# Cross-attention, two-token attention and mixture of experts on one core: the first expert's weight pair loaded earlier, its first matmuls in the first tile's period, two set-up folds in the second

## The chip, the cores and the metric

One core of one Trainium2 chip runs the whole program. The metric is the device time of one execution in microseconds. Before the change it was 219.65 us, the median of three runs from 219.12 to 220.10 us.

## The reference

`x` is 2 x 1024 x 256 in float32. The kernel computes, with all widths 256:

```
x  = x + xattn(layernorm(x), ctx)            # 77 context rows, one head, relu(x W), softmax
h  = layernorm(x)
y1 = ln1(h + mha(h))                         # 4 heads; attention over the leading axis, of length 2
y2 = ln2(y1 + moe(y1))                       # 8 experts, top 1, capacity 256
x  = x + y2
moe: h = disp @ w1[e] + b1[e];  y = h @ w2[e] + b2[e]     # no nonlinearity between them
```

Since nothing stands between the two layers of an expert, the kernel multiplies the weights first: w12[e] = w1[e] @ w2[e] is 256 x 256, and the bias becomes b1[e] @ w2[e] + b2[e].

## The kernel before, in words

The tokens are worked in 8 tiles (NJ) of 128 positions, each with both entries of the leading axis (L = 2), in feature-major (`x_ft`) and token-major form (`x_sb`). All five engines run programs written out by hand over periods k = 0 to 9. In period k, TensorE does the scores and the attended rows of tile k (`scores`, `probs_transposes`, `attended`), the attention of tile k-1 (`h_transposes`, `query`, `value`, `gate_and_key_bias`, `key_value_diff`, `o_transposes`, `out_projection`), the router places of tile k-2, and the projection of tile k+1 (`x1_rep`). VectorE does the matching softmax, norms, attention products and routing, ScalarE copies PSUM to SBUF and does exp and tanh, GpSimd does the reciprocal roots, some adds and the scatter of routed rows to `slot_rows` in HBM. When all tiles are scattered, the experts' rows come back, are multiplied by w12, normed, and scattered to the output.

**w12 units.** The weight product of the 8 experts is 128 matmuls ("units") of 128 x 128 by 128 x 256 (L881), 16 to an expert, 8 accumulating in each half of the bank `AC`. They have no tile to wait for, and lie in three gaps of each period: gap 0 after `attended`, gap 1 after `x1_rep`, gap 2 between `o_transposes` and `out_projection`. The table `UNITS` (L31) gives their number for each period and gap. Unit numbers run on, so `gap` (L942) derives expert, half and slice. ScalarE's `w12_copies` and the places of the bias sums follow from the same table: `b12_sums(e)` (L885, 16 records of narrow matmuls) goes into gap 1 of a period once 16(e+1) units are done, at most one in a period, and VectorE's `b12_add(e)` follows it.

**Waits between the engines.** `x1_rep(k+1)` writes the PSUM bank `TB` that `residual(k)` on VectorE reads (L529), so it waits for `s_xres`. `o_transposes(k-1)` waits for the last step of `mixed` (L568). `h_transposes(k)` waits for `normed(k)` (L539). `normed` on VectorE waits for `rstd("h", k)` on GpSimd. After that, GpSimd's `kept_rows(k)` (L259) adds a row of constants to the residual; for k = 0 it waits for the load of `rows`.

**Weights.** `ring` has two buffers of w1 and w2 of one expert, 2 MB each. The sync engine (SP) issues all weight and token loads in one queue in a fixed order (L178 to L204): `wx`, tile 0, a wait for tile 0, `wnat`, `win`, tile 1, `wo`, `rows`, tiles 2 and 3, a wait for `win`, the first ring buffer, `b1`, `b2`, a wait for `rows`, the second ring buffer, a wait for the first, tiles 4 to 7. Later loads (`load_w`, L205) wait for the units and the bias sum that free the buffer.

**Set-up folds.** Two of the constant folds need weights. `wo_gate_setup` (L924, 8 records of 8 columns) multiplies the out-projection by the router's weights; `setup_out_gate` on VectorE (L663) copies the result into `wo_sb`. `bias_setup` (L933, 4 records of 264 columns and 4 of 8) then multiplies the value bias by that; `setup_bo2` on VectorE (L667) writes `bo2`, for which GpSimd's `biased_h(0)` waits. In the kernel before, TensorE does the first fold after `attended(0)` and the second after `x1_rep(1)`, ahead of `h_transposes(0)`.

```
for k in range(NJ + 2):
    ...
            h_transposes(k - 1)
    ...
            attended(k)
        if k == 0:
            wo_gate_setup()
        gap(k, 0)
    ...
            x1_rep(k + 1)
        finished = gap(k, 1)
```

Of the kernel before, what the change touches and what calls it, by code (L numbers as in the profile page):

```python
# [13 lines left out]
L, D, NJ, E, H, HD, S2, FT = 2, 256, 8, 8, 4, 64, 77, 8  # L14
# [13 lines left out]
R_BO, R_G1, R_BE1, R_G2, R_BE2 = range(5)  # L28


UNITS = [(0, 0, 0), (4, 6, 2), (4, 6, 2), (4, 4, 4), (4, 6, 2), (4, 6, 2), (4, 6, 2), (4, 4, 4), (4, 8, 4), (8, 4, 16)]  # L31

# [1 line left out]
def block_kernel(nc, x_tok, x_fm, wx, ctx_fm, ctx_nat, mask, win, wnat, wo, cols, rows_in, b1t, w12in, b2, cst_in, out, xdisp):  # L36
    with ExitStack() as ctx:
# [21 lines left out]
        ring = sb("ring", [P, 2, 2, FT, D])  # L59
# [116 lines left out]
        @block.sync  # L176
        def _(sp):
            sp.dma_start(wx_sb[:, :, :], wx).then_inc(s_wx, 16)  # L178
            sp.dma_start(x_ft[:, 0], x_fm[:, 0]).then_inc(s_xf[0], 16)
            sp.dma_start(x_sb[:, 0], x_tok[:, 0]).then_inc(s_xt[0], 16)  # L180
            sp.wait_ge(s_xf[0], 16)
            sp.dma_start(wn_sb, wnat).then_inc(s_wn, 16)
            sp.dma_start(win_sb[:, :, 0:3 * D], win).then_inc(s_win, 16)
            sp.dma_start(x_ft[:, 1], x_fm[:, 1]).then_inc(s_xf[1], 16)
            sp.dma_start(x_sb[:, 1], x_tok[:, 1]).then_inc(s_xt[1], 16)
            sp.dma_start(wo_sb[:, :, 0:D], wo).then_inc(s_wo, 16)
            sp.dma_start(rows[:, :, :].rearrange("p r d -> p (r d)"), rows_in.partition_broadcast(P)).then_inc(s_rows, 16)
            sp.dma_start(x_ft[:, 2:4], x_fm[:, 2:4]).then_inc(s_xf[2], 16)
            sp.dma_start(x_sb[:, 2:4], x_tok[:, 2:4]).then_inc(s_xt[2], 16)
            sp.wait_ge(s_win, 16)  # L190
            sp.dma_start(ring[:, 0].rearrange("p w t d -> p (w t d)"), w12in[0]).then_inc(s_w[0], 16)
            sp.dma_start(b1c[:, :, :].rearrange("p t e -> p (t e)"), b1t).then_inc(s_b1, 16)
            sp.wait_ge(s_zb, 1)
            sp.dma_start(b12p[0:32, :, :].rearrange("p e d -> p (e d)"), b2.partition_broadcast(32)).then_inc(s_b2, 16)
            sp.wait_ge(s_rows, 16)
            sp.dma_start(ring[:, 1].rearrange("p w t d -> p (w t d)"), w12in[1]).then_inc(s_w[1], 16)
            sp.wait_ge(s_w[0], 16)
            sp.dma_start(x_ft[:, 4:NJ], x_fm[:, 4:NJ]).then_inc(s_xf[3], 16)
            sp.dma_start(x_sb[:, 4:NJ], x_tok[:, 4:NJ]).then_inc(s_xt[3], 16)
            sp.wait_ge(s_zero, 1)  # L200
            sp.wait_ge(s_w[1], 16)
            for e in range(E):
                sp.dma_start(xdisp[e * CAP:(e + 1) * CAP].rearrange("(p r) d -> p (r d)", p=P), zero).then_inc(s_zd, 16)

            def load_w(e):  # L205
                sp.wait_ge(s_w12p, e - 1)
                sp.wait_ge(s_bp, e - 1)
                sp.dma_start(ring[:, e % 2].rearrange("p w t d -> p (w t d)"), w12in[e]).then_inc(s_w[e % 2], 16)

            def store_base(j):  # L210
                sp.wait_ge(s_based, j + 1)
                sp.dma_start(out_t[:, :, j], x_sb[:, j]).then_inc(s_bst, 16)

            load_w(2)
            load_w(3)
            store_base(0)
            store_base(1)
            load_w(4)
            store_base(2)
            load_w(5)  # L220
            store_base(3)
            store_base(4)
            load_w(6)
            store_base(5)
            load_w(7)
            store_base(6)
            sp.wait_ge(s_scat, 16 * T)
            for e in range(E):
                if e == 3:
                    sp.wait_ge(s_bp, E)  # L230
                if e == 0:
                    sp.dma_start(slots[:, e, :, 0:D], xe_rows[:, e, :, 0:D]).then_inc(s_xe[e], 16)
                    sp.dma_start(slots[:, e, :, D:DW], xe_rows[:, e, :, D:DW]).then_inc(s_xe0, 16)
                else:
                    sp.dma_start(slots[:, e], xe_rows[:, e]).then_inc(s_xe[e], 16)
                if e == 3:
                    store_base(7)
            sp.wait_ge(s_out, 16 * 2 * E)
# [259 lines left out]
        def _(dve):  # L498
# [164 lines left out]
            def setup_out_gate():  # L663
                dve.wait_ge(s_wgp, 1)
                dve.tensor_copy(wo_sb[:, :, D:GC], PP[:, 1, 48:64].rearrange("p (c e) -> p c e", c=2)).then_inc(s_woG, 1)
# [8 lines left out]
            for k in range(NJ + 2):  # L674
                if k >= 2:
                    projected_r(k - 2)
                if 1 <= k <= NJ:
                    diff(k - 1)
                if k < NJ:
                    shift_max(k)  # L680
                if k >= 2:
                    stats_y(k - 2)
                    gained_y(k - 2)
                if k + 1 < NJ:
                    stats_x(k + 1)
                if k >= 2:
                    nlogits(k - 2)
                    choose(k - 2)
                    normed_y(k - 2)
                if k == 0:  # L690
                    setup_gate()
                if k < NJ:
                    residual(k)
                if k == 0:
                    setup_out_gate()
                if 1 <= k <= NJ:
                    scored(k - 1)
                if 1 <= k <= NJ:
                    mixed(k - 1)
                if k >= 2:  # L700
                    route(k - 2)
                done = (sum(sum(u) for u in UNITS[:k]) + sum(UNITS[k][:2])) // 16
                if 1 <= k <= NJ and added < min(done, E - 3):
                    if added == 0:
                        dve.wait_ge(s_b2, 16)
                    b12_add(added)
                    added += 1
                if k < NJ:
                    normed(k)
                if k == 0:  # L710
                    setup_bo2()
                if k == NJ:
                    b12_add(E - 3)
                if k >= 2:
                    stats_b(k - 2)
# [64 lines left out]
        def _(pe):  # L780
# [183 lines left out]
            for k in range(NJ + 2):  # L964
                if 1 <= k <= NJ:
                    h_transposes(k - 1)
                if k < NJ:
                    if k == 0:
                        pe.wait_ge(s_x2n, 1)
                    scores(k)  # L970
                if 1 <= k <= NJ:
                    if k == 1:
                        pe.wait_ge(s_win, 16)
                        pe.wait_ge(s_kM, 1)
                    query(k - 1)
                    value(k - 1)
                    gate_and_key_bias(k - 1)
                if k == 0:
                    pe.wait_ge(s_cst, 16)
                    pe.wait_ge(s_ctxn, 16)  # L980
                    router_setup()
                if k < NJ:
                    probs_transposes(k)
                if 1 <= k <= NJ:
                    key_value_diff(k - 1)
                if k < NJ:
                    attended(k)
                if k == 0:
                    wo_gate_setup()
                gap(k, 0)  # L990
                if k == NJ + 1:
                    for e in range(2):
                        bias(e)
                if k >= 2:
                    router_places(k - 2)
                if k + 1 < NJ:
                    x1_rep(k + 1)
                finished = gap(k, 1)
                if 1 <= k <= NJ and done_b < min(finished, E - 3):
                    if k >= 2:  # L1000
                        pe.wait_ge(s_r, k - 1)
                    b12_sums(done_b)
                    done_b += 1
                if k == NJ:
                    pe.wait_ge(s_xres, NJ)
                    b12_sums(E - 3)
                if k == NJ + 1:
                    b12_sums(E - 2)
                if k == 0:
                    bias_setup()  # L1010
                if 1 <= k <= NJ:
                    o_transposes(k - 1)
                gap(k, 2)
                if 1 <= k <= NJ:
                    if k >= 2:
                        pe.wait_ge(s_r, k - 1)
                        pe.wait_ge(s_pick, k - 1)
                    if done_b:
                        pe.wait_ge(s_b12, done_b)
                    out_projection(k - 1)  # L1020
# [88 lines left out]
```

## Time and profile before

| what | value |
|---|---|
| median of three runs | 219.65 us (219.12 to 220.10) |
| the profiled execution's own time | 218.56 us |
| its span | 216.8 us |
| TensorE matmuls busy | 193.3 us, 89% |
| VectorE busy | 154.8 us, 71% |
| GpSimd busy | 116.9 us |
| ScalarE busy | 66.4 us |
| mean granted clock of TensorE | 0.958 |
| moved by DMA | 39.97 MB |

Times in rows are microseconds from the start of the span unless marked ns. A row of the timeline is one group of equal instructions one after the other: start, length from the first start to the last end, engine, line, operation, tiles and shapes, count, and in brackets the idle time of the engine before it with what ended it. A float32 matmul stands in the records twice (x8 is four matmuls). Because matmuls are pipelined, lengths overlap a little at the seams; the distance from one start to the next is the better price, and the text uses it.

### The profile page before, as it was taken

What the parts mean: (1) busy time and instruction counts of PE and PEld (TensorE: products, weight loads), DVE (VectorE), ACT (ScalarE), POOL (GpSimd) and SP (SyncE); (2) the same over time, 40 slices, a digit from 0 to 9 for tenths busy, and PEclk for the clock granted to TensorE, in tenths of its full rate; (3) what the DMA queues carried; (4) which work ended last, traced back from release to release, by engine and by line L of the source; (5) the groups of instructions that cost most, each with busy time, mean ns of one, the idle gap of its engine ahead of it and who ended that gap; (6) DMA issues with size and microseconds to landing.
All of it is one profiled execution on the core that took longest, in us unless ns stands there. A gap on an engine that the chain in (4) does not pass through costs nothing.

```text
span 216.8 us, 3329 instructions
## 1 busy us (share of the span) xinstructions
PE 193.3 (89%) x1042; PEld 153.1 (71%) x1042; DVE 154.8 (71%) x501; ACT 66.4 (31%) x179; POOL 116.9 (54%) x183
## 2 busy tenths in 40 slices
PE   2899999999999999999999999889999999999100
PEld 1778978877877878787787787577886778777000
DVE  0536647698798799899979979988838304899950
ACT  2120322232442143252242334113231162356320
POOL 2174234224568578298477656648564660066673
PEclk9985999999999999999999999999999999999955
DMA  6899999940912742102282174390365189812201
GB/s 186 306 372 440 269 405 407 384 169 3 332 57 100 269 168 110 35 3 97 48 342 81 65 284 156 120 357 30 122 236 207 46 257 306 315 38 85 86 27 50
DMA packets 11881, 39.97 MB, mean 184 GB/s; under 512 B 1885, under 2 KB 4977, under 8 KB 10552
## 3 DMA queue, kind: packets, MB, share of 16 engines
q1 hardware_dynamic: 9248, 34.28, 43.7%
q0 software_dynamic: 2096, 5.05, 6.5%
q10 hardware_dynamic: 520, 0.44, 0.7%
q8 instruction: 8, 0.13, 0.2%
q14 instruction: 9, 0.07, 0.1%
HBM read 28.49 MB, written 12.62 MB: 190 GB/s over the span
## 4 chain that ended last, share of the span: by engine, by line
PE 77%; POOL 7%; DVE 6%; issue 5%; DMA 2%; ACT 1%; POOLq 1%; DVEq 0%
PE psW L881 23%; PE psTB L787 8%; PE psP L858 7%; POOL out_x L366 7%; PE psQ L831 6%; PE psKV L851 6%; PE psTA L812 4%; PE psTB L806 3%; PE psV L839 3%; PE psTB L794 3%; PE psP L895 2%; DMA wx_sb<-in_wx 2%; PE psV L844 1%; PE psTB L800 1%; PE psQ L902 1%
## 5 line engine op out<-in xcount | busy, mean ns | idle before, releaser
L881 PE MATMUL psW<-ring 128*128 128x256 f32 x256 | 60.0, 380 | 0.0
L881 PEld LDWEIGHTS psW<-ring 128*128 128x128 f32 x256 | 47.7, 190 | 6.9 <-issue 0.9
L366 POOL DMA_INDIRECT out_x<-disp,arena x16 | 17.0, 1060 | 18.5 <-DVE disp L760 12.1
L302 POOL DMA_INDIRECT slot_rows<-disp,slot x16 | 16.3, 1017 | 11.8 <-DVE slot L631 6.8
L259 POOL TENSOR_TENSOR disp<-xres,rows 128x512 f32<-128x512 f32 x8 | 10.3, 1288 | 14.3 <-DVE o_sb L568 14.3
L787 PE MATMUL psTB<-arena,wc 128*128 128x256 f32 x64 | 17.2, 417 | 0.4 <-DVE xres L529 0.2
L831 PE MATMUL psQ<-win_sb,hT 128*128 128x256 f32 x64 | 15.9, 391 | 0.7 <-ACT hT L378 0.7
L858 PE MATMUL psP<-wo_sb,oT 128*128 128x264 f32 x64 | 15.9, 392 | 0.0
L851 PE MATMUL psKV<-win_sb,hd 128*128 128x512 f32 x32 | 15.1, 595 | 0.0
L787 PEld LDWEIGHTS psTB<-arena,wc 128*128 128x128 f32 x64 | 12.7, 208 | 2.4 <-issue 0.7
L858 PEld LDWEIGHTS psP<-wo_sb,oT 128*128 128x128 f32 x64 | 11.7, 190 | 3.1 <-issue 1.1
L386 ACT ACTIVATE x1T<-psTB 128x512 f32<-128x512 f32 x8 | 4.8, 597 | 29.1 <-PE psTB L787 29.1
L831 PEld LDWEIGHTS psQ<-win_sb,hT 128*128 128x128 f32 x64 | 11.5, 189 | 2.2 <-ACT hT L378 0.9
L574 DVE TENSOR_TENSOR r_sb<-psP,hb 128x528 f32<-128x528 f32 x8 | 5.7, 708 | 9.8 <-PE psP L858 9.8
L283 POOL TENSOR_TENSOR zw<-zn,rows 128x512 f32<-128x512 f32 x8 | 10.4, 1296 | 3.3 <-ACT zn L431 3.1
L265 POOL TENSOR_TENSOR hb<-h_sb,bo 128x512 f32<-128x512 f32 x8 | 10.1, 1268 | 2.8 <-DVE bo L671 2.5
L431 ACT ACTIVATE zn<-disp,nmb,rstd_b 128x256 f32<-128x256 f32 x16 | 8.7, 591 | 7.9 <-POOL nmb L278 7.9
L378 ACT ACTIVATE hT<-psTA 128x512 f32<-128x512 f32 x8 | 4.8, 597 | 20.1 <-PE psTA L812 20.1
L378 ACT ACTIVATE oT<-psTA 128x512 f32<-128x512 f32 x8 | 4.8, 597 | 19.4 <-PE psTA L812 19.4
L529 DVE SCALAR_TENSOR_TENSOR xres<-psTB,rsum,x_sb 128x256 f32<-128x256 f32 x16 | 7.0, 480 | 4.5 <-PE psTB L806 4.3
L442 ACT ACTIVATE disp<-disp,nmr,rstd_z 128x256 f32<-128x256 f32 x16 | 8.7, 591 | 5.0 <-DVE nmr L750 5.0
L545 DVE TENSOR_TENSOR hd<-hT 128x256 f32<-128x256 f32 x8 | 7.6, 952 | 3.1 <-ACT hT L378 3.1
(167 smaller groups left out, 414.6 us busy)
## 6 DMA issues: line engine op xcount, KB each, us to landing
ring<-in_w12in SPq DMA_DIRECT2D x8, 2048.0 KB, 7.6
slot_rows<-disp SPq DMA_DIRECT2D x8, 514.0 KB, 8.2
arena<-slot_rows SPq DMA_DIRECT2D x7, 514.0 KB, 6.0
out_x<-x_sb SPq DMA_DIRECT2D x8, 256.0 KB, 3.7
arena<-in_x_fm SPq DMA_DIRECT2D x1, 1024.0 KB, 8.6
x_sb<-in_x_tok SPq DMA_DIRECT2D x1, 1024.0 KB, 11.8
win_sb<-in_win SPq DMA_DIRECT2D x1, 768.0 KB, 7.6
rows<-in_rows SPq DMA_DIRECT2D x1, 640.0 KB, 8.4
```

Source lines behind the costliest of these rows:

```text
L259: pool.tensor_tensor(disp_lj[:, :, j, D:2 * D], xres[:, j % 2], bc(rows[:, R_BE2, :]), ALU.add).then_inc(s_xb, 1)
L265: pool.tensor_tensor(hb[:, j % 2, :, 0:D], h_sb[:, j % 2], bc(bo2[:, 0:D]), ALU.add).then_inc(s_hb, 1)
L283: pool.tensor_tensor(zw[:, :, :], zn[:, :, :], bc(rows[:, R_G2, :]), ALU.mult).then_inc(s_zw, 1)
L302: pool.indirect_dma_start(out=xdisp, out_offset=bass.IndirectOffsetOnAxis(ap=slot[:, l, j:j + 1], axis=0), in_=disp[:, l * NJ + j, :], in_ ...
L366: pool.indirect_dma_start(out=out_rows, out_offset=bass.IndirectOffsetOnAxis(ap=slots_i[:, e, s, TOK:TOK + 1], axis=0), in_=zo[:, c:c + D] ...
L378: act.activation(dst, src, ACT.Copy).then_inc(done, 1)
L431: last = act.activation(zn[:, l, :], disp[:, l * NJ + j, 0:D], ACT.Identity, scale=rs["b"][:, j % 2, l:l + 1], bias=nmb[:, l:l + 1])
L787: last = pe.matmul(TB[:, h * L * P:(h + 1) * L * P], wc[:, c, h * P:(h + 1) * P], x_ft[:, j, c, :], start=(c == 0), stop=(c == 1))
L831: last = pe.matmul(QB[:, l * D:(l + 1) * D], hT[:, c, l * P:(l + 1) * P], win_sb[:, c, 0:D], start=(c == 0), stop=(c == 1))
L851: last = pe.matmul(KV[:, :], hd[:, c, :], win_sb[:, c, D:3 * D], start=(c == 0), stop=(c == 1))
L858: last = pe.matmul(PP[:, l, 0:GC], oT[:, c, l * P:(l + 1) * P], wo_sb[:, c, :], start=(c == 0), stop=(c == 1))
L881: mm = pe.matmul(AC[:, c * D:(c + 1) * D], ring[:, e % 2, 0, t, c * P:(c + 1) * P], ring[:, e % 2, 1, t, :], start=(t == 0), stop=(t == 7))
```

## The change

The sync engine issues tile 1 ahead of `win`, then the first ring buffer (2 MB), then `win`; a wait for tile 1 follows, and the rest keeps its order. The wait for `win` ahead of the ring is gone. `UNITS` puts 4 units into gap 0 of period 0 (before: none), and over the later periods it reads 12, 12, 12, 12, 10, 10, 10, 18, 28 for periods 1 to 9 (before: 12 in periods 1 to 7, then 16 and 28). Both tables sum to 128. `wo_gate_setup` moves from period 0 to period 1, ahead of `query(0)`, and `bias_setup` to behind `query(0)`; on VectorE, `setup_out_gate` and `setup_bo2` move behind `shift_max(1)`. By the rule for bias sums, `b12_sums(2)` moves from period 5 to period 4.

```diff
-UNITS = [(0, 0, 0), (4, 6, 2), (4, 6, 2), (4, 4, 4), (4, 6, 2), (4, 6, 2), (4, 6, 2), (4, 4, 4), (4, 8, 4), (8, 4, 16)]
+UNITS = [(4, 0, 0), (4, 6, 2), (4, 6, 2), (4, 6, 2), (4, 4, 4), (4, 4, 2), (2, 6, 2), (4, 4, 2), (4, 10, 4), (8, 4, 16)]
...
             sp.dma_start(wn_sb, wnat).then_inc(s_wn, 16)
-            sp.dma_start(win_sb[:, :, 0:3 * D], win).then_inc(s_win, 16)
             sp.dma_start(x_ft[:, 1], x_fm[:, 1]).then_inc(s_xf[1], 16)
             sp.dma_start(x_sb[:, 1], x_tok[:, 1]).then_inc(s_xt[1], 16)
+            sp.dma_start(ring[:, 0].rearrange("p w t d -> p (w t d)"), w12in[0]).then_inc(s_w[0], 16)
+            sp.dma_start(win_sb[:, :, 0:3 * D], win).then_inc(s_win, 16)
+            sp.wait_ge(s_xf[1], 16)
             sp.dma_start(wo_sb[:, :, 0:D], wo).then_inc(s_wo, 16)
...
             sp.dma_start(x_sb[:, 2:4], x_tok[:, 2:4]).then_inc(s_xt[2], 16)
-            sp.wait_ge(s_win, 16)
-            sp.dma_start(ring[:, 0].rearrange("p w t d -> p (w t d)"), w12in[0]).then_inc(s_w[0], 16)
             sp.dma_start(b1c[:, :, :].rearrange("p t e -> p (t e)"), b1t).then_inc(s_b1, 16)
...
                 if k < NJ:
                     shift_max(k)
+                if k == 1:
+                    setup_out_gate()
+                    setup_bo2()
...
                     residual(k)
-                if k == 0:
-                    setup_out_gate()
...
                     normed(k)
-                if k == 0:
-                    setup_bo2()
...
                         pe.wait_ge(s_kM, 1)
+                        wo_gate_setup()
                     query(k - 1)
+                    if k == 1:
+                        bias_setup()
                     value(k - 1)
...
                 if k < NJ:
                     attended(k)
-                if k == 0:
-                    wo_gate_setup()
                 gap(k, 0)
...
-                if k == 0:
-                    bias_setup()
                 if 1 <= k <= NJ:
                     o_transposes(k - 1)
```

## Rows read from the trace of the kernel before

**Rows 1.** The page, parts 2 and 4: granted clock in 40 slices; the chain's engines

```profile
PEclk9985999999999999999999999999999999999955
...
PE 77%; POOL 7%; DVE 6%; issue 5%; DMA 2%; ACT 1%; POOLq 1%; DVEq 0%
```

**Rows 2.** Busy time by engine, granted clock, DMA share and GB/s, two stretches

```profile
14.00:21.00 7.00, 6.76 (x20) 5.78 (x21) 4.77 (x17) 0.18 (x1) 3.33 (x7) 0.51 1.03 412
21.00:200.00 179.00, 176.80 (x974) 139.25 (x973) 137.54 (x446) 59.44 (x164) 97.99 (x152) 1.00 0.50 180
```

**Rows 3.** Timeline of TensorE, periods 0 and 1

```profile
14.23 2.08 PE L806 MATMUL psTB<-ctx_sb,probsT 77*128 77x256 f32 x4 [0.47 <-ACT probsT L378]
16.10 1.72 PE L930 MATMUL psP<-win_sb,arena 128*128 128x8 f32 x8
17.67 3.61 PE L787 MATMUL psTB<-arena,wc 128*128 128x256 f32 x8
21.11 1.05 PE L937 MATMUL psP<-wo_sb,arena 128*128 128x264 f32 x4
...
22.37 0.63 PE L812 MATMUL psTA<-cst,h_sb 128*128 128x128 f32 x4
```

**Rows 4.** Timeline of the sync engine's issues, start of the span

```profile
4.98 0.33 SPq L182 DMA_DIRECT2D arena<-in_wnat  x1
...
12.93 0.33 SPq L191 DMA_DIRECT2D ring<-in_w12in  x1
...
25.52 0.33 SPq L198 DMA_DIRECT2D arena<-in_x_fm  x1
```

**Rows 5.** DMA issues: engine, operation, count, KB each, median us to landing

```profile
ring<-in_w12in SPq DMA_DIRECT2D x8, 2048.0 KB, 7.6
...
arena<-in_wnat SPq DMA_DIRECT2D x1, 512.0 KB, 4.8
```

**Rows 6.** Timeline of VectorE, periods 0 and 1

```profile
14.28 0.75 DVE L501 BATCH_NORM_STATS2 stats_x<-x_sb 128x6 f32<-128x256 f32 x2 [1.83 <-DMA x_sb<-in_x_tok]
...
19.45 1.66 DVE L539 TENSOR_SCALAR h_sb<-xres,mv_h,rstd_h 128x256 f32<-128x256 f32 x2 [1.02 <-POOL rstd_h L255]
...
29.95 0.88 DVE L529 SCALAR_TENSOR_TENSOR xres<-psTB,rsum,x_sb 128x256 f32<-128x256 f32 x2 [3.43 <-PE psTB L806]
```

**Rows 7.** Timeline of GpSimd, period 0

```profile
19.37 1.26 POOL L259 TENSOR_TENSOR disp<-xres,rows 128x512 f32<-128x512 f32 x1
```

**Rows 8.** Line 539 on VectorE, all its instructions: ns min/median/max

```profile
L539 DVE TENSOR_SCALAR h_sb<-xres,mv_h,rstd_h x16: 400/406/1366, 19.4 to 143.3; 128x256 f32<-128x256 f32 x16
```

**Rows 9.** Busy time by engine, granted clock, DMA: periods 5, 6 and 7

```profile
92.01:110.02 18.01, 18.00 (x104) 14.20 (x103) 15.63 (x51) 5.49 (x17) 12.87 (x21) 1.00 0.21 70
110.02:128.11 18.09, 18.00 (x104) 14.19 (x103) 15.71 (x51) 6.08 (x18) 11.66 (x20) 1.00 0.43 157
128.11:145.24 17.13, 16.05 (x97) 12.65 (x96) 14.90 (x47) 5.48 (x17) 10.65 (x18) 1.00 0.58 222
```

**Rows 10.** Timeline of TensorE, periods 5 to 7

```profile
101.25 1.97 PE L787 MATMUL psTB<-arena,wc 128*128 128x256 f32 x8
103.05 2.75 PE L881 MATMUL psW<-ring 128*128 128x256 f32 x12
105.73 1.07 PE L895 MATMUL psP<-ring,b1c 128*32 128x256 f32 x16
...
119.34 1.97 PE L787 MATMUL psTB<-arena,wc 128*128 128x256 f32 x8
...
141.24 0.66 PE L812 MATMUL psTA<-cst,o_sb 128*128 128x128 f32 x4 [1.08 <-DVE o_sb L568]
```

**Rows 11.** Timeline of VectorE, periods 5 and 6

```profile
104.97 0.69 DVE L568 TENSOR_TENSOR o_sb<-prod,v1c 128x512 f32<-128x512 f32 x1
...
118.31 0.88 DVE L529 SCALAR_TENSOR_TENSOR xres<-psTB,rsum,x_sb 128x256 f32<-128x256 f32 x2
```

**Rows 12.** Busy time by engine, from tile 4's `r_sb` to tile 6's `xres`

```profile
110.20:119.20 9.00, 9.00 (x51) 7.24 (x49) 8.26 (x28) 3.67 (x11) 6.99 (x13) 1.00 0.50 195
```

## The prediction, made before the changed kernel was run

> **What bounds the kernel now.** First the page: the granted clock by slice and the engines of the chain that ended last. TensorE holds 77% of that chain, and its clock is full but for a dip in slices 3 and 4 [rows 1]. Then the busy times of two stretches (columns: stretch, length, busy time of TensorE matmuls, its weight loads, VectorE, ScalarE, GpSimd, then granted clock, DMA share, GB/s). From 21 to 200 us TensorE is busy 176.8 of 179 us at full clock; from 14 to 21 us it is just as busy at 0.51, that is at 1.2 instead of 2.4 GHz [rows 2]. So TensorE is full almost everywhere, the change takes no matmul away, and the reader should ask only three things: how much work runs in the slow stretch, when the first h transposes start, and whether TensorE is full for its own sake in the later periods or only because the units cover a wait.
>
> The third has a clear answer. In periods 4 to 6 `x1_rep` starts the moment VectorE has written `xres`: in period 6 the second `xres` record ends at 118.31 + 0.88 = 119.19 us, and `x1_rep` starts at 119.34 [rows 10, 11]. Ahead of that VectorE works 8.26 of 9.00 us, the rest being hand-overs too short to use [rows 12]. The units of gap 0 fill just the time that VectorE needs. The same in gap 1: `o_sb` is ready at 104.97 + 0.69 = 105.66 us, and TensorE comes from units at 105.73 to the bias sum [rows 10, 11]. In period 7 the fill is too short already, and TensorE idles 1.08 us for `o_sb` [rows 10]. VectorE is the second bound, close behind.
>
> **Prices.** One unit costs (105.73 - 103.05) / 6 = 0.45 us at full clock, `x1_rep` 103.05 - 101.25 = 1.80 us [rows 10]. At the low clock `x1_rep` took 21.11 - 17.67 = 3.44 us, about double [rows 3].
>
> **Part 1, when the units of period 0 can start.** They wait for the first ring buffer. `wnat` is issued at 4.98 and lands 4.8 us later, at 9.8 [rows 4, 5]. `win` landed at 12.93, when SP, which waited for it, issued the ring load; so `win` held the queue for about 3.1 us, and tile 1, landed at 14.28 behind it, comes at about 11.2 without it [rows 4, 6]. The ring load of 2.1 MB then takes 5.1 us at the 412 GB/s of 14 to 21 us [rows 2], which gives 16.3 us, the lower bound. The upper one is the median ring load's 7.6 us from issue to landing [rows 5], a fixed part included that a queued load hides: 18.8 us. (The first ring load took 25.52 - 12.93 = 12.6 us, but behind other loads [rows 4].) I take 16.8, nearer to the rate measured in this very stretch. `attended(0)` starts at 14.23 and is followed at 16.10 [rows 3], so TensorE waits 0.2 to 2.7 us, by my value 0.7.
>
> By the Trainium skill (DMA: Bandwidth & Descriptors, specifications) the HBM limit of a core is about 358 GB/s and the fabric's ceiling 435; an estimate by these is 4.8 to 5.9 us for the pair, landing at 16.0 to 17.1. The trace's 412 GB/s [rows 2] stands between the two, so here the measurement decides.
>
> **Part 2, the start of the h transposes.** Before, they started at 22.37 [rows 3]. After, from 16.8: four units (1.8 us at full clock) and `x1_rep` (1.8) are 3.6 us of full-clock work. If the clock comes back at 21.0 as before, the first 4.2 us do 2.1 of it, and 1.5 remain: 22.5 us, a change of +0.1. The wait for `h_sb` doesn't bind: it was written by 21.11 [rows 6]. It may come sooner: `rows` now lands behind the ring pair and `win`, at about 21 us, so `kept_rows(0)` on GpSimd, which ran at 19.37 beside `h_sb` [rows 7], starts later. The `h_sb` pair took 1.66 us there; the median is 0.41 us for one [rows 6, 8]. That is worth 0.8 us only where TensorE waits for `h_sb`.
>
> **Part 3, the folds.** `wo_gate_setup` took 17.67 - 16.10 = 1.57 us at the low clock, so 0.8 at the full one; `bias_setup` took 22.37 - 21.11 = 1.26 us at the full clock [rows 3]. In period 1 both stand on TensorE's path whole: +2.05 us. VectorE now waits inside its queue for `bias_setup`, with `stats_x(2)` and `residual(1)` behind it, and GpSimd with `biased_h(0)`, the gate parts and the root for tile 2. I cost these at nothing: before `residual(1)` VectorE idles 3.43 us for `attended` [rows 6], and `attended` moves back by as much. Without that cover it would cost up to the 2.05 us again. `win` and `wo` land by about 20 us, before `query(0)`; SP's added wait for tile 1 ends at about 10.5, while the queue is full for 10 us more: nothing.
>
> **Part 4, the four units taken from later periods.** Period 5 loses two units and the bias sum in gap 1. TensorE reaches `o_transposes` at 103.05 + 4 x 0.45 = 104.85 instead of 105.73 + 1.0, but `o_sb` comes at 105.7: 0.9 us of new wait. The bias sum (1.0 us) is paid in period 4 instead, whose two units pushed from gap 1 to gap 2 pay for it there. Period 6 loses two units in gap 0, and `x1_rep` still waits for `xres` until 119.34: nothing is gained. Period 7 loses two and period 8 gets two: nothing. So of 4 x 0.45 = 1.8 us, all 1.8 go into waits for VectorE. Price of this part: 0, with bounds of -1.8 (no wait) and +0.3 (the shifted phase of GpSimd's adds; periods 5 and 6 differ by 0.08 us in length as it is [rows 9]).
>
> **The sum.** 0.1 + 2.05 + 0 = +2.1 us on the profiled execution's 218.56, so 220.7. That execution lies 1.1 us under the median of the runs, 219.65; the median becomes 221.7. A measurement of this kernel tells about 0.5%, 1.1 us, from no change.
>
> **The rivals.**
> *A, the forecast*: low clock until 21, no gain from the four units: 221.7. Chance 0.40.
> *B, the clock comes back early.* The clock was low while `attended` and eight matmul records of 8 columns ran, and it came back 3.3 us into the dense `x1_rep` [rows 2, 3]. Now dense units follow `attended` with only a short wait. If it came back 1 us after the units start, at 17.8, 0.5 us of work is done by then and 3.1 remain: 20.9 us, 1.5 before the 22.37. Sum -1.5 + 2.05 = +0.6: 220.2. For it: the folds' narrow records leave this stretch. Against it: a wait for the pair stands in it. Chance 0.24.
> By the Trainium skill (TensorE: Matmul & The Clock Gate, Part 1) the throttled clock is the default and sustained activity releases it; by that, the denser stretch should recover sooner, and 220.2 would be the result if the pair lands on time. No row shows this.
> *C, the pair lands late*, at 18.8 us, the upper bound. The units run at the low clock, and the idle time ahead of them keeps it low until 24 or so: 5.2 us do 2.6, 1.0 remains, transposes at 25.0: +2.6 + 2.05 = +4.7: 224.3. The change then doesn't do what it says: the units fill no idle time. Chance 0.08.
> *D, the faster side: the four units are saved.* Place: `x1_rep` in period 6 and `o_transposes` in period 5. If VectorE's chain there is shorter by 0.9 us than in the rows (GpSimd's adds no longer falling beside its two-input operations, say), the -1.8 is real. With the clock of B that makes -1.2: 218.4; chance 0.18. It decides from a landing by 17 us and waits at these two places under 0.3 us in sum. Against it: `x1_rep` starts 0.15 us behind `xres` in period 6 [rows 10, 11], and in three more periods alike.
> *E, the same with the clock of A*: +0.3: 219.95. Chance 0.10.
>
> **How the numbers follow.** Faster is D, 0.18; within 0.5% are B and E, 0.34; slower are A and C, 0.48. The range reaches from D's value to past A's, leaving out half of D and most of C: 218.4 to 223.1. A's own range, from the landing time and Part 4, is 220.6 to 223.1.
>
> **What would show it.** The first unit's start against the ring's landing (16.3 to 18.8), and whether TensorE idles ahead of it. The granted clock from 14 to 21 us. `h_transposes(0)` at 22.5 (B: under 21.2). From there to tile 1's transposes 2.0 us more than before. A new idle of 0.9 us ahead of `o_transposes` in period 5, and of 0.9 ahead of `x1_rep` in period 6. The distance from tile 1's transposes to the end unchanged within 0.4 us. I am wrong if that distance shrinks by over a microsecond, or if the second period doesn't grow by the folds.

## The result, and the profile after

The changed kernel takes 222.73 us, the median of four runs (222.57 to 224.32), against 219.49 us for the kernel before (219.12 to 220.10) beside it: ratio 1.0149, 95% interval 1.0105 to 1.0193. A second measurement, twelve runs of the changed kernel, gave 1.0098, interval 1.0065 to 1.0131. The change is slower, by 1 to 1.5%; both intervals lie wholly above 1.

The profiled execution has a span of 221.1 us, 4.3 over the 216.8 of before. The page's granted clock and its chain by engine:

```profile
PEclk9976999999999999999999999999999999999855
...
PE 72%; DVE 10%; POOL 7%; issue 6%; DMA 2%; ACT 1%; POOLq 1%; DVEq 0%
```

The dip of the clock sits in nearly the same slices as in [rows 1]. TensorE's share of the chain fell from 77 to 72%, VectorE's rose from 6 to 10%: new waits for VectorE stand in it. The table follows from the starts of TensorE's groups in the timelines, all in microseconds. r2 is the changed kernel run and profiled once more (below).

| stretch | before | after | r2, changed again |
|---|---|---|---|
| start of `attended(0)` | 14.23 | 16.88 | 15.91 |
| to the first h transposes | 8.14 | 6.94 | 6.11 |
| period 1 (to tile 1's h transposes) | 16.67 | 18.80 | 19.26 |
| period 2 | 17.80 | 17.80 | 17.81 |
| period 3 | 17.95 | 18.11 | 18.08 |
| period 4 | 17.22 | 17.92 | 17.92 |
| period 5 | 18.01 | 17.22 | 17.21 |
| period 6 | 18.09 | 18.02 | 18.01 |
| period 7 | 17.13 | 17.07 | 17.05 |
| period 8, to tile 7's o transposes | 12.65 | 13.52 | 13.52 |
| from there to expert 0's transposes | 19.32 | 19.22 | 19.21 |
| to the end of the span | 39.59 | 39.60 | 39.81 |

Each stretch from tile 1's h transposes to expert 0's repeats within 0.03 us between two profiles of the same code. What does not repeat is the start, before `attended(0)`, where the two programs issue the same compute. Of the 4.3 us, 2.65 are that late start; -1.20 + 2.13 = +0.9 are the first two periods, and +0.7 the rest, which [rows 10, 11] let one expect in part.

The timeline of TensorE in the changed kernel, periods 0 and 1 (answers to [rows 3]):

```profile
8.53 2.93 PE L787 MATMUL psTB<-arena,wc 128*128 128x256 f32 x8
...
16.88 2.08 PE L806 MATMUL psTB<-ctx_sb,probsT 77*128 77x256 f32 x4 [0.47 <-ACT probsT L379]
18.75 2.94 PE L881 MATMUL psW<-ring 128*128 128x256 f32 x8
21.52 1.89 PE L787 MATMUL psTB<-arena,wc 128*128 128x256 f32 x8
23.82 0.66 PE L812 MATMUL psTA<-cst,h_sb 128*128 128x128 f32 x4 [0.41 <-DVE h_sb L540]
24.31 1.01 PE L794 MATMUL psTB<-x2n,x1T 128*128 128x77 f32 x8
25.16 1.00 PE L930 MATMUL psP<-win_sb,arena 128*128 128x8 f32 x8
...
27.83 1.05 PE L937 MATMUL psP<-wo_sb,arena 128*128 128x264 f32 x4
...
42.62 0.60 PE L812 MATMUL psTA<-cst,h_sb 128*128 128x128 f32 x4
```

The projection of tile 0 takes 2.93 us there against 1.89 before. The 2.65 us by which `attended(0)` is late are made up of 0.31 at the first load's landing (the first matmul starts at 4.64 instead of 4.33), 0.42 between it and the projection, 1.04 from the projection to the scores, and 0.88 behind them, where the granted clock fell at 14.0 us, ahead of `attended(0)` instead of with it. Why the first records ran slower isn't shown: the granted clock reads 1.00 from 4.5 to 14 us in both profiles. The units begin right behind `attended`, with no wait in brackets; the ring pair had landed (below). The h transposes wait 0.41 us for `h_sb`. The two folds (L930, L937 and the row after it) stand whole between the scores and `value`.

The sync engine's queue, issue and landing of the first ring load (answers to [rows 4, 5]); the first view is its timeline, the second line 186 alone:

```profile
6.64 0.43 SPq L186 DMA_DIRECT2D ring<-in_w12in  x1
...
21.22 0.35 SPq L197 DMA_DIRECT2D ring<-in_w12in  x1
```

```profile
DMA to landing us min/median/max: 10.4/10.4/10.4
```

It landed at 6.64 + 10.4 = 17.0 us. The timeline of TensorE in periods 5 to 7 (answers to [rows 10]):

```profile
105.90 1.97 PE L787 MATMUL psTB<-arena,wc 128*128 128x256 f32 x8 [0.23 <-DVE xres L530]
...
110.38 0.66 PE L812 MATMUL psTA<-cst,o_sb 128*128 128x128 f32 x4 [0.79 <-DVE o_sb L569]
...
122.91 1.97 PE L787 MATMUL psTB<-arena,wc 128*128 128x256 f32 x8 [0.88 <-DVE xres L530]
...
144.80 0.66 PE L812 MATMUL psTA<-cst,o_sb 128*128 128x128 f32 x4 [1.07 <-DVE o_sb L569]
...
146.90 2.02 PE L858 MATMUL psP<-wo_sb,oT 128*128 128x264 f32 x8 [0.58 <-DVE b12p L636]
```

`o_transposes` in period 5 waits 0.79 us for `o_sb`, `x1_rep` in period 6 waits 0.88 for `xres`, `o_transposes` in period 7 waits 1.07 as before, and `out_projection` in period 7 waits 0.58 for VectorE's add of the bias sum. That last wait was not there before, with four units ahead of it:

```profile
141.73 1.89 PE L881 MATMUL psW<-ring 128*128 128x256 f32 x8
143.46 1.94 PE L858 MATMUL psP<-wo_sb,oT 128*128 128x264 f32 x8
```

### The profile page after: what moved, and what is told of

Its sections match the earlier page's. It is cut to its first block, busy times and chain, and to the rows that moved or that the text cites. A ratio compares the mean times of both kernels' runs of the same rounds, so it can differ in the third digit from the quotient of the medians.

```text
span 221.1 us, 3329 instructions
## 1 busy us (share of the span) xinstructions
PE 194.7 (88%) x1042; PEld 153.8 (70%) x1042; DVE 154.2 (70%) x501; ACT 66.4 (30%) x179; POOL 116.4 (53%) x183
## 4 chain that ended last, share of the span: by engine, by line
PE 72%; DVE 10%; POOL 7%; issue 6%; DMA 2%; ACT 1%; POOLq 1%; DVEq 0%
PE psW L881 20%; PE psP L858 7%; PE psTB L787 6%; POOL out_x L367 6%; PE psQ L831 6%; PE psKV L851 5%; PE psTA L812 4%; PE psTB L806 3%; PE psV L839 3%; PE psTB L794 3%; PE psP L895 2%; DMA wx_sb<-in_wx 2%; DVE xres L530 2%; PE psV L844 1%; PE psTB L800 1%
## 5 line engine op out<-in xcount | busy, mean ns | idle before, releaser
L881 PE MATMUL psW<-ring 128*128 128x256 f32 x256 | 61.2, 385 | 0.0
L881 PEld LDWEIGHTS psW<-ring 128*128 128x128 f32 x256 | 48.5, 193 | 7.3 <-issue 0.9
L787 PE MATMUL psTB<-arena,wc 128*128 128x256 f32 x64 | 16.5, 404 | 1.3 <-DVE xres L530 1.1
L284 POOL TENSOR_TENSOR zw<-zn,rows 128x512 f32<-128x512 f32 x8 | 10.4, 1294 | 3.3 <-ACT zn L432 3.2
L806 PEld LDWEIGHTS psTB<-ctx_sb,probsT 77*128 77x128 f32 x32 | 6.5, 206 | 4.8 <-issue 3.3
```

The source lines that it names most:

```text
L284: pool.tensor_tensor(zw[:, :, :], zn[:, :, :], bc(rows[:, R_G2, :]), ALU.mult).then_inc(s_zw, 1)
L787: last = pe.matmul(TB[:, h * L * P:(h + 1) * L * P], wc[:, c, h * P:(h + 1) * P], x_ft[:, j, c, :], start=(c == 0), stop=(c == 1))
L806: last = pe.matmul(TB[:, l * D:(l + 1) * D], probsT[:, l * P:(l + 1) * P], ctx_sb[:, l, :], start=True, stop=True)
L881: mm = pe.matmul(AC[:, c * D:(c + 1) * D], ring[:, e % 2, 0, t, c * P:(c + 1) * P], ring[:, e % 2, 1, t, :], start=(t == 0), stop=(t == 7))
```

## The experiments

Each ratio is to runs of the kernel before on the same chip.

**r1, the kernel before again.** No edit.

> The kernel before, unchanged, for the noise and for the start of the span. Theory 1 (the start is luck): in the profile of the changed kernel the attended rows of tile 0 began at 16.88 us against 14.23 before, because the projection of tile 0 ran at the low clock; this has nothing to do with the change, so this run may show either start, 14.2 or 16.9, and the time is within 0.3% of 219.5. Theory 2 (the start is the change's): 14.2 us here every time.

Ratio 1.0025, 0.9992 to 1.0058. Its profile has `attended(0)` at 15.65 us and the first h transposes at 23.84, 8.19 apart; all later periods as before within 0.03 us. So the kernel before can start late too, though by 1.4 us and not by 2.65. In the ten profiles whose matmuls up to there are the same (all but r9 and r10), the start goes in the order of the projection's length: 14.23 to 14.45 where tile 0's projection took 1.89 us, 15.65 in r1 with 2.58, 16.88 in the profile after with 2.93. The new order of loads doesn't push it: with it `attended(0)` began at 14.35 in r5 and 14.65 in r7. Its span was 218.4 us, 1.6 over the first profile, and the first h transposes account for 1.5 of it.

**r2, the changed kernel again.** No edit.

> The changed kernel, unchanged. Theory 1 (luck at the start): about 2.8 us over the kernel before (2.13 for the folds in the second period, 0.7 for the later periods, start even within 1.5), and the attended rows of tile 0 may begin at 14.2. Theory 2 (the new DMA order causes the late clock at the start): 3.3 us over, attended at 16.9 again.

Ratio 1.0098, 1.0065 to 1.0131, about 2.1 us. `attended(0)` at 15.91, neither of the two values. From there to the first h transposes it took 6.11 us, 2.08 less than the kernel before in r1. The clock, in two quarter-microsecond rows and the stretch between:

```profile
16.75:17.00 0.25, 0.25 (x3) 1.00 1.01 406
17.25:20.50 3.25, 3.25 (x10) 0.51 1.06 399
20.75:21.00 0.25, 0.25 (x3) 1.00 0.85 279
```

It was low for 3.4 us instead of 6.8 [rows 2]. At half clock 3.4 us cost 1.7 of work, most of the 2.08. And `rows` landed late (SP, which waits for it, issued the second ring load at 20.62), so `kept_rows(0)` on GpSimd no longer stood beside `h_sb`. VectorE's row:

```profile
20.18 0.73 DVE L540 TENSOR_SCALAR h_sb<-xres,mv_h,rstd_h 128x256 f32<-128x256 f32 x2 [1.08 <-POOL rstd_h L256]
```

It takes 0.73 us against 1.66 [rows 6]. This brought nothing here: with 1.66 us `h_sb` would have been written at 21.84, still before TensorE began the h transposes at 22.02. Part of the gain is given back in period 1, 19.26 instead of 18.80. TensorE's row of the second scores shows where:

```profile
22.02 0.60 PE L812 MATMUL psTA<-cst,h_sb 128*128 128x128 f32 x4
22.87 1.12 PE L794 MATMUL psTB<-x2n,x1T 128*128 128x77 f32 x8 [0.25 <-ACT x1T L387]
```

In the kernel before, `bias_setup` stood between `x1_rep(1)` and the h transposes, and ScalarE's relu of tile 1 ran beneath it. Without that cover the scores come 0.85 us behind the h transposes instead of 0.47 (they began at 22.84 there, behind the 22.37 of [rows 3]).

How often the clock comes back early can be read from the unprofiled runs, since each reports its mean granted clock. The three profiled executions with 3.4 us of low clock after 14 us (r2, r6, r9) have a mean of 0.965 to 0.967, the other nine, all with 6.8, have 0.954 to 0.960; half of 3.4 us in a span of 220 is the difference, 0.008. Runs by their mean clock:

| code of the first two periods | runs | at 0.963 or more |
|---|---|---|
| kernel before, beside the experiments | 80 | 0 |
| the same code there: r1, r3 (loads in the new order), r8 | 34 | 0 |
| folds moved, no units (r4) | 12 | 0 |
| units, folds not moved (r7) | 10 | 0 |
| units and folds moved: after, r2, r5, r6 | 4, 12, 4, 10 | 0, 8, 1, 6 |
| warm start: r9 (kernel before), r10 (changed kernel) | 14, 9 | 1, 0 |

So in this kernel rival B's early return goes with the units and the folds' move together, and comes in 15 of 30 executions then. (An execution with a further low stretch elsewhere would be missed by this mark.) In r2's twelve it is worth 1.5 us: a mean span of 219.5 with it and 221.0 without, against 218.0 for the kernel before. What decides between the two within one program isn't shown.

**r3, only the order of the loads.**

```diff
             sp.dma_start(wn_sb, wnat).then_inc(s_wn, 16)
-            sp.dma_start(win_sb[:, :, 0:3 * D], win).then_inc(s_win, 16)
...
+            sp.dma_start(ring[:, 0].rearrange("p w t d -> p (w t d)"), w12in[0]).then_inc(s_w[0], 16)
+            sp.dma_start(win_sb[:, :, 0:3 * D], win).then_inc(s_win, 16)
+            sp.wait_ge(s_xf[1], 16)
...
-            sp.wait_ge(s_win, 16)
-            sp.dma_start(ring[:, 0].rearrange("p w t d -> p (w t d)"), w12in[0]).then_inc(s_w[0], 16)
```

> The kernel before with only the new order of SP's loads. Theory 1: TensorE never waits for a load in the kernel before after the first, and wo and rows land before they are needed, so no difference: within 0.3 us of the kernel before. Theory 2 (order delays the start): the projection of tile 0 at the low clock, attended at 16.9, 1 to 3 us slower.

Ratio 0.9987, 0.9957 to 1.0016: no difference. `attended(0)` at 14.86, the first h transposes 8.18 us later, although `kept_rows(0)` came late here too and the `h_sb` pair took 0.73 us: TensorE wasn't waiting for it. The order costs nothing and brings nothing by itself.

**r4, only the folds moved.** The edits of `wo_gate_setup`, `bias_setup`, `setup_out_gate` and `setup_bo2` from the diff above; `UNITS` and the loads as before.

> The kernel before with only the two folds moved into the second period; order of loads and units as before. Theory 1: the second period grows by 2.1 us (18.8 instead of 16.7 between the first two h transposes); x1_rep for tile 1 then starts at about 17.4 when xres is written, at the low clock until 21, ends at about 20.8, and the h transposes start with h_sb at about 21.2, 1.2 earlier than before. Sum +0.9 us. Rival (the folds were free in period 1, the loss is the units'): 0 or -1 us.

Ratio 1.0031, 0.9994 to 1.0068. The timeline of TensorE:

```profile
17.40 3.75 PE L787 MATMUL psTB<-arena,wc 128*128 128x256 f32 x8 [1.13 <-DVE xres L530]
21.13 0.85 PE L812 MATMUL psTA<-cst,h_sb 128*128 128x128 f32 x4
...
40.25 0.60 PE L812 MATMUL psTA<-cst,h_sb 128*128 128x128 f32 x4
```

`x1_rep` waits 1.13 us for `xres` and runs at the low clock; the h transposes come 6.68 us after `attended(0)`, 1.5 sooner than in r3. Period 1 takes 19.12 us, 2.45 more than before. Net +0.95 us to tile 1's h transposes: moved alone, the folds lose, by the 0.9 that was expected, though each half came out larger. Its span is not to be compared directly: the way from expert 0's transposes to the end took 40.66 us instead of 39.6, with a wait of 1.3 us for the reload of an expert's rows in it.

**r5, two units back from period 8 to period 7.**

```diff
-UNITS = [(4, 0, 0), (4, 6, 2), (4, 6, 2), (4, 6, 2), (4, 4, 4), (4, 4, 2), (2, 6, 2), (4, 4, 2), (4, 10, 4), (8, 4, 16)]
+UNITS = [(4, 0, 0), (4, 6, 2), (4, 6, 2), (4, 6, 2), (4, 4, 4), (4, 4, 2), (2, 6, 2), (4, 4, 4), (4, 8, 4), (8, 4, 16)]
```

> The changed kernel with the two units of period 8 put back into gap 2 of period 7 (rows (4,4,4) and (4,8,4), as before the change). Theory 1: in the changed kernel out_projection(6) waited 0.58 us for VectorE's b12_add, since only two units lay between o_transposes and it; with four the wait goes. Period 7 grows by only 0.06 us, to 17.1, and the way from tile 7's h transposes to its o transposes shrinks by 0.87 to 12.65. Sum -0.8 us against the changed kernel. Rival (that wait is not new time, it stands where a wait for oT would be): 0.

Ratio 1.0105, 1.0030 to 1.0180; the interval is too wide to tell it from the changed kernel. The profile tells: period 7 takes 17.12 us and period 8 to tile 7's o transposes 12.66. Together that is 0.81 less than in the profile after. TensorE's rows:

```profile
143.74 0.66 PE L812 MATMUL psTA<-cst,o_sb 128*128 128x128 f32 x4 [1.07 <-DVE o_sb L569]
144.23 1.89 PE L881 MATMUL psW<-ring 128*128 128x256 f32 x8
145.96 1.94 PE L858 MATMUL psP<-wo_sb,oT 128*128 128x264 f32 x8
```

`out_projection` has no wait. The two units in gap 2 of period 7 had been covering the add of the bias sum. The span, 220.6 us, doesn't show the gain: a wait of 1.1 us for the reload of an expert's rows came late in it, and the first two periods took 1.5 us more than in the profile after, while `attended(0)` began 2.5 us sooner. The waits of TensorE in this profile (columns: who waited, for whom, total, times, longest):

```profile
PE psTB L1028 <- DMA arena<-slot_rows: 1.1, 1, 1.1
```

The start of this profile bears on the forecast. Its first two periods are the changed kernel's own, and its `attended(0)` is the one nearest to the 14.23 that the forecast assumed:

```profile
14.35 1.89 PE L806 MATMUL psTB<-ctx_sb,probsT 77*128 77x256 f32 x4 [0.47 <-ACT probsT L379]
16.20 3.78 PE L881 MATMUL psW<-ring 128*128 128x256 f32 x8
19.77 2.70 PE L787 MATMUL psTB<-arena,wc 128*128 128x256 f32 x8
22.31 0.60 PE L812 MATMUL psTA<-cst,h_sb 128*128 128x128 f32 x4
```

The pair landed at 6.37 + 9.8 = 16.2 us, the weight load of the first unit waited 0.7 us for it, the clock was low until 21.4, and the h transposes came at 22.31, 7.96 us behind `attended(0)`: next to nothing gained on the 8.14 of before. With period 1's 19.25 us, tile 1's h transposes come 27.21 us after `attended(0)`.

**r6, the four units taken from period 8 alone.**

```diff
-UNITS = [(4, 0, 0), (4, 6, 2), (4, 6, 2), (4, 6, 2), (4, 4, 4), (4, 4, 2), (2, 6, 2), (4, 4, 2), (4, 10, 4), (8, 4, 16)]
+UNITS = [(4, 0, 0), (4, 6, 2), (4, 6, 2), (4, 6, 2), (4, 4, 4), (4, 6, 2), (4, 6, 2), (4, 4, 4), (4, 4, 4), (8, 4, 16)]
```

> The changed kernel with the four units of period 0 taken from period 8 alone; periods 5 and 6 have 12 again. Theory 1 (VectorE bounds periods 5 and 6, so the units moved out of them were swallowed by waits): periods 5 and 6 keep their lengths within 0.1 us (17.2 and 18.0) although each gets two units more, period 7 17.1, and from tile 7's h transposes to its o transposes 11.3 instead of 13.5. Sum -2.2 us against the changed kernel. Rival (TensorE bounds them): periods 5 and 6 grow by 0.9 each and the sum is -0.4.

Ratio 1.0068, 1.0031 to 1.0106. Periods 5 and 6 took 17.22 and 17.91 us, with two units more in each than in the profile after (17.22 and 18.02). So the units in these gaps cost nothing, and taking them away gains nothing: VectorE bounds both periods. Period 7 took 17.11 and the stretch of period 8 11.17, as expected, 2.35 less than after. But the way from tile 7's o transposes to expert 0's grew from 19.22 to 20.69 us, and 1.5 of the gain went back. The waits of TensorE, and VectorE's row of the logits in period 9:

```profile
PE psP L866 <- DVE hot L620: 1.3, 1, 1.3
```

```profile
167.19 0.36 DVE L590 SCALAR_TENSOR_TENSOR nl<-r_sb,rstd_y,nbwg 128x8 f32<-128x8 f32 x2 [2.09 <-POOL rstd_y L256]
```

TensorE waits 1.3 us for the router's one-hot rows, VectorE 2.09 us for the root of tile 7's variance from GpSimd. In GpSimd's queue the root stands behind a product of the tile before, which itself waits for ScalarE:

```profile
164.75 1.47 POOL L284 TENSOR_TENSOR zw<-zn,rows 128x512 f32<-128x512 f32 x1 [1.21 <-ACT zn L432]
166.18 0.19 POOL L254 TENSOR_TENSOR vareps_y<-mv_y,epst 128x2 f32<-128x2 f32 x1
166.45 0.70 POOL L256 TENSOR_TENSOR rstd_y<-vareps_y,mhalf 128x2 f32<-128x2 f32 x1
```

Shortening period 8 meets a third bound, GpSimd's queue.

**r7, order and units, folds where they were.** The changed kernel's loads and `UNITS` with the kernel before's places for the folds.

> The new order of loads and the new units, with the two folds left where the kernel before has them. Theory 1: from attended(0) to the first h transposes the units add 1.8 us at full clock or 2.5 with part of it at the low clock (8.2 becomes 10 to 10.7), the second period is 16.7 again, the later periods as in the changed kernel (+0.7). Sum +2.5 to +3.2 against the kernel before, so about 1 us worse than the changed kernel: moving the folds was the part that made room. Rival (the folds' move is the loss): under 1 us over the kernel before.

Ratio 1.0112, 1.0064 to 1.0159, about +2.4 us. From `attended(0)` to the first h transposes 9.91 us, period 1 16.67, later periods as in the changed kernel. To tile 1's h transposes that is 26.58 us from `attended(0)`, against 24.81 before and 25.74 and 25.37 in the two profiles of the changed kernel. But r7 had 6.8 us of low clock, all of it behind `attended(0)`, where r2 had 3.4 and the profile after had 2.8 of its 6.8 ahead of it. r5 is like r7 in this, and took 27.21. So at equal clock the folds' move made no room, it cost 0.6 us. Where the clock comes back early, as in none of r7's ten runs, it makes up for 1.2 of what the units add. The ratios of r2 and r7 don't separate the two kernels.

**r8, the kernel before with period 7's idle time filled.**

```diff
-UNITS = [..., (4, 4, 4), (4, 8, 4), (8, 4, 16)]
+UNITS = [..., (8, 2, 4), (4, 6, 4), (8, 4, 16)]
```

> The kernel before with two units of period 8 in period 7 ((8,2,4) and (4,6,4)), where TensorE idles 1.08 us ahead of o_transposes. Theory 1: the idle time takes them, period 7 stays at 17.1 and the way from tile 7's h to its o transposes shrinks from 12.65 to 11.8. Sum -0.85 us, 0.4%. Rival (the expert's change inside period 7 brings a wait for the copy of w12, or VectorE's chain moves too): 0.

Ratio 1.0034, 0.9999 to 1.0069: no gain, as the rival had it. Period 7 grew by 0.8 us to 17.91. The timelines of TensorE and of ScalarE:

```profile
140.61 1.10 PE L881 MATMUL psW<-ring 128*128 128x256 f32 x4 [0.66 <-ACT w L378]
...
142.91 0.66 PE L812 MATMUL psTA<-cst,o_sb 128*128 128x128 f32 x4 [0.20 <-DVE o_sb L568]
```

```profile
139.87 0.60 ACT L378 ACTIVATE w<-psW 128x512 f32<-128x512 f32 x1 [3.72 <-PE psW L881]
...
140.93 0.19 ACT L417 ACTIVATE th<-s 128x8 f32<-128x8 f32 x1
```

With eight units in gap 0 expert 4 is finished there, and ScalarE, which works in order, waits for its copy ahead of the tanh. TensorE waits 0.66 us for that copy. VectorE waits 1.07 us for the tanh instead of 0.28, and `o_sb`, which needs it, comes 0.8 us later against the h transposes than in the kernel before. Period 8's stretch did shrink, by 0.86 to 11.79 us, but the way from tile 7's o transposes to expert 0's grew by as much, from 19.32 to 20.19, with a wait of 0.80 us for the one-hot rows in it: the bound of r6 again.

**r9 and r10, a warm TensorE at the start.** Both kernels with twelve matmuls of constants that are used for nothing; the result stays as it is.

```diff
+            warm(7)
             pe.wait_ge(s_wx, 16)
...
                         pe.wait_ge(s_x2n, 1)
+                        warm(3)
...
+                if k == 0:
+                    warm(2)
                 if k < NJ:
                     attended(k)
```

> The kernel before with matmuls that compute nothing needed (constant times constant, 128 columns, into a bank that is free then): seven ahead of the first load's landing, three in the wait ahead of scores(0), two in the wait ahead of attended(0). They leave the result as it is. Theory 1 (the scatter of the starts is the clock at the start, and the loss in the later periods is the change's own): the projection of tile 0 runs at the full clock in every run, attended(0) begins at 13.0 us or sooner instead of 14.2 to 16.9, and the time falls by 1.5 to 3 us and scatters less. Rival (the start is set by the loads, the clock only goes with it): attended(0) at 14.2 at best, no difference.

> The changed kernel with the same idle matmuls. With the start that way earlier, the units of period 0 must wait for the first ring pair, which landed at 17.0 and 16.4 us in two profiles of the changed kernel: TensorE idles from about 14 to 16.5, and the h transposes start at 20 or later, whereas the warm kernel before has them at 18.5 to 20. Theory 1: the gap between the two kernels widens to 3.5 to 5 us (2.5 the second period, 0.7 the later ones, the rest that wait). Rival (start luck made the difference between the two): the gap shrinks below 1.5 us.

r9: ratio 0.9982, 0.9949 to 1.0015, no difference (medians 219.33 and 219.45 us), where 1.5 to 3 us were expected. Its profile does show the start that was forecast: the projection of tile 0 in 1.89 us, `attended(0)` at 12.99, the first h transposes at 19.95, a span of 214.5. That execution took 216.25 us, the fastest of 14; the others lie between 218.35 and 220.46. It is also the only one with a mean granted clock over 0.960, so its 214.5 hold both the early start and 3.4 us less of low clock. Among the others six have a mean of 0.950 to 0.952, a level that is rarer in the kernel before (15 of 80 runs under 0.955); when their `attended(0)` began isn't known.

r10: ratio 1.0082, 1.0050 to 1.0114, a gap of 2.5 us between the two medians, against an expected 3.5 to 5; in the two profiled executions it is 5.7, but r9's is the one with the short low stretch, worth about 1.7 of it. Neither theory's number holds for the medians. The mechanism forecast for it is in the trace of TensorE:

```profile
12.77 1.13 PE L810 MATMUL psTB<-ctx_sb,probsT 77*128 77x256 f32 x4
16.11 3.78 PE L885 MATMUL psW<-ring 128*128 128x256 f32 x8 [2.21 <-DMA ring<-in_w12in]
19.68 2.92 PE L791 MATMUL psTB<-arena,wc 128*128 128x256 f32 x8
22.44 0.60 PE L816 MATMUL psTA<-cst,h_sb 128*128 128x128 f32 x4
```

With `attended(0)` at 12.77 the units wait 2.21 us for the ring pair, then they and most of `x1_rep` run at the low clock, which lasts until 21.8, and the h transposes start at 22.44 instead of 19.95.

## Why the prediction was right, point by point

*Direction and mechanism.* It forecast +2.1 us by A, a later second period and no gain from the four units. Measured: +3.2 us in the first measurement, +2.1 in the second. The direction and the two reasons hold. That the second measurement meets the number is luck: it mixes executions of two kinds. By their mean spans, those with the clock low until 21 or so lie 3.0 us over the kernel before and those with B's early return 1.5 (r2), where the forecast had 2.1 for A and 0.6 for B. Both are short by 0.9 us, and the profiles show 1.1 that the sum lacked: 0.4 in Part 3 and 0.7 in Part 4.

*Part 1, the landing.* 16.8 forecast, 17.0 measured after, 16.4 in r2, 16.2 in r5, 16.5 in r6 and 16.1 in r10. SP's added wait hid, as said; r3 shows the order at no cost. The landings don't choose between the two bandwidth figures set beside the forecast. TensorE's wait for the pair (0.7 us forecast) does not appear after, because `attended(0)` came late there; it is 0.7 in r5, on the weight load, and 2.2 in r10.

*Part 2, the first h transposes.* Forecast 22.5, found 23.82 and 22.02. The forecast took the start of `attended(0)` for a constant at 14.23; it moved between 12.8 and 16.9 among twelve profiles. Where it held nearly, in r5 with 14.35 and a clock low until 21.4, the h transposes came at 22.31: the working of this part is right for A's clock. Against `attended(0)` the stretch was forecast at 8.3 us and took 7.96 there, 6.94 in the profile after and 6.11 in r2. In r2 the clock's early return made the difference, as rival B had it. In the profile after the low stretch lasted 6.8 us, but 2.8 of them lay ahead of `attended(0)`, so that the stretch is short and the start late by the same cause. By the Trainium skill (TensorE: Matmul & The Clock Gate, Part 1) sustained activity releases the throttle. The counts under r2 agree in part: the denser stretch recovers early in 15 of 30 executions and the code of before in none of 114, but r2 and the profile after, with the same instructions and 3.4 and 6.8 us of low clock, show that it isn't certain, and r9 had it once with the folds in place and no units.

*Part 3, the folds.* +2.05 forecast, +2.13 after, and +2.45 to 2.60 where the h transposes followed `x1_rep` at once. The missing 0.4 us is a cover that was not named: the bias fold had hidden ScalarE's relu of tile 1. The waits in VectorE's and GpSimd's queues cost nothing, as forecast: no row of TensorE in period 1 shows a wait for either.

*Part 4, the later periods.* The foreseen waits came at their places and sizes: 0.79 us for `o_sb` in period 5 (0.9 forecast), 0.88 for `xres` in period 6 (0.9). The step that failed is "Period 7 loses two and period 8 gets two: nothing". Period 7 shortened by 0.06 us, not 0.9, since the two units of gap 2 covered VectorE's `b12_add`, for which `out_projection` waits; r5 shows it undone. Together with 0.16 us in period 3, whose cause no run separates, the part measured +0.7 instead of 0, beyond the upper bound of +0.3 and beyond the 0.4 within which the prediction wanted the distance from tile 1's transposes to the end unchanged.

*The rivals.* B's clock, to which the forecast gave 0.42 (B and D), came in half of the executions with this start, with a sum of +1.5 and not +0.6 for the reasons of Parts 3 and 4. C's idle ahead of the units was seen in r10, with a start that the kernel itself doesn't have and a pair that wasn't late; it didn't keep the clock low until 24, the low stretch ended at 21.8. D and E (the units saved) fall: r6 puts the units back into periods 5 and 6 at no cost.

*What stays open.* Why the first matmuls run slower in some executions, so that `attended(0)` starts anywhere from 14.2 to 16.9 us in profiles whose matmuls up to there are the same, at a granted clock that reads 1.00. What decides whether the clock stays low for 3.4 or for 6.8 us. How much of the difference between the two ratios, 1.0149 and 1.0098, each accounts for: none of the first measurement's four runs had the early return, eight of the second's twelve had. No kernel tried here beats the kernel before clearly; r3's order alone and r9 are level with it.

## What to carry to other kernels

Filler work that hides another engine's chain has no price while it hides it, and moving it away has no gain; read for each gap which wait would end last without it, and look behind every gap for each wait that its work covers (here a bias add behind two matmuls, a relu behind a fold). Work that must run once is cheapest where the engine idles anyway: moved from a full stretch into another full stretch it only changes place, and may uncover something. And before a difference of 1% is read from two profiles, take the same code twice, compare the stretches that repeat, and look at the mean granted clock of every run for a second kind of execution.

## What the runs showed of the hardware that was not expected

The stretch from tile 1's h transposes to expert 0's repeats within 0.03 us per period over profiles of the same code, while the start of `attended(0)` moved by 1.4 us in two profiles of the kernel before and by 1.0 in two of the changed kernel. The low stretch of the granted clock that begins between 14.0 and 17.3 us lasted 3.4 us in r2, r6 and r9 and 6.8 us in the nine other profiles, and nothing between, r2 being the same code as after. The first matmuls ran at half rate while the granted clock read 1.00: four records of 256 columns took 2.05 us at 4.6 us in the profile after, eight took 1.89 at 21.5. The pair of `tensor_scalar` records that writes `h_sb` for tile 0 on VectorE took 1.66 to 1.68 us in the six profiles where GpSimd's `kept_rows(0)` ran beside it and 0.73 to 0.74 in the six where it came later.
